# First stage's result turned by VectorE into four buffers, V weighed in 64x32 tiles, and the projection's weight turned by VectorE

## The diff under test

- First stage: the sum is turned by VectorE's transpose (within 32x32 squares) straight into one of four buffers; TensorE's transposes and ScalarE's copies of it are gone. It is stored by rows of squares, and the phases Q, K and V load it in four transfers that put the squares in place, as F did before. The freed PSUM bank becomes a fourth one for the turned weight blocks.
- From the third pass on, the low part of every second x tile is computed by GpSimd.
- The layer norm weights and biases are loaded by rows of 32 and turned once by VectorE.
- Attention: V is kept as 64x32 tiles, not block-diagonal; each matmul of 128x64 becomes two of 64x32. The turned probabilities have four buffers; their third and fourth groups are turned ahead of all the weighing, and the weighing is in two halves.
- The projection's weight is turned by VectorE in phase V, and loaded by squares.

```diff
-    cT_d = dram("cT_d", True)
+    cT_d = dram("cT_d", False)
...
-        cT_sb = sb("cT_sb", [P, 2, OB, P], F32, cond)
...
+        cT_sb = sb("cT_sb", [P, 4, QO], F32, cond)
...
-        v_bd = sb("v_bd", [P, 2, HEADS // 2, 2 * DH], F32, attn)
-        pT_sb = sb("pT_sb", [P, 2, 4, P], F32, attn)
+        v_heads = sb("v_heads", [P, 2, HEADS // 2, DH], F32, attn)
+        pT_sb = sb("pT_sb", [P, 4, 4, P], F32, attn)
...
-            return (xps[0], xps[1], wps[1])[g % 3]
+            return (xps[0], xps[1], wps[1], wps[0])[g % 4]
...
-                with nc.allow_non_contiguous_dma(reason="layer norm weights by square"):
-                    for a in range(NB):
-                        sp.dma_start(ln_cols[a * SQ:(a + 1) * SQ, n, :],
-                                     (q_w, q_b, k_w, k_b)[n].rearrange("(m j) -> j m", j=SQ)).then_inc(cols_in, 16)
+                for a in range(NB):
+                    sp.dma_start(ln_raw[a * SQ:(a + 1) * SQ, n, :],
+                                 (q_w, q_b, k_w, k_b)[n].rearrange("(m j) -> m j", j=SQ)).then_inc(cols_in, 16)
...
-                sp.wait_ge(xs_lo_ready, i - 2)
+                sp.wait_ge(xs_lo_ready[1 - i % 2], (i - 3) // 2 + 1)
...
-                sp.wait_ge(cT_ready[u], c_tiles(i) + 2)
-                sp.dma_start(cT_d[t, :, OB * q:OB * q + OB, :], cT_sb[:, u, :, :]).then_inc(cT_stored[u], 16)
+                sp.wait_ge(c_turned[u], c_tiles(i) + 2)
+                sp.dma_start(cT_d[t, :, QO * q:QO * (q + 1)], cT_sb[:, t % 4, :]).then_inc(cT_stored[t % 4], 16)
...
-                if i == STEPS - 8:
-                    for w in range(2):
-                        load_act(Q, w, 0, w)
+                if 0 <= i - (STEPS - 10) < 2 * NB:
+                    load_first(*divmod(i - (STEPS - 10), NB))
...
-                elif p == O:
-                    for g in range(4):
-                        src = w_out.rearrange("n (c g d) -> n g c d", g=4, d=DH)[bass.ds(b * P, P), g, :, :]
-                        sp.dma_start(w_raw[:, g * KC * DH:(g + 1) * KC * DH].rearrange("p (c d) -> p c d", d=DH), src).then_inc(w_loaded, 16)
...
-                if p == Q and isinstance(t, int) and t < 2:
-                    sp.wait_ge(x_turned, 2 * NT)
-                    sp.wait_ge(cT_stored[u], 16 * (PAIRS * (QUARTERS - 1) + 1) + 1)
...
-                if p == F:
-                    load_squares(act_raw[:, u, :, :].rearrange("p k n -> p (k n)"), turned_tile(tr_d[O], t), act_loaded[u])
+                if p in (Q, K, V, F):
+                    load_squares(act_raw[:, u, :, :].rearrange("p k n -> p (k n)"), turned_tile(act_src[p], t), act_loaded[u])
...
+            def load_first(t, b):
+
+                if b == 0:
+                    sp.wait_ge(x_turned, 2 * NT)
+                    sp.wait_ge(cT_stored[t], 16 * (NT // 4 * (QUARTERS - 1) + 1) + 1)
+                dst = act_raw[b * SQ:(b + 1) * SQ, t, :, :].rearrange("i k (a j) -> i k a j", a=NB)
+                sp.dma_start(dst, turned_tile(cT_d, t)[b]).then_inc(act_loaded[t], 16)
...
-                if g >= 3:
-                    pe.wait_ge(wc_lo_ready, g - 2)
+                if g >= 4:
+                    pe.wait_ge(wc_lo_ready, g - 3)
...
-            def turn_c(i):
-
-                u = i % 2
-                pe.wait_ge(c_ready[u], c_tiles(i) + 1)
-                pe.wait_ge(cT_ready[u], c_tiles(i) + 1)
-                pe.wait_ge(cT_ready[1 - u], c_tiles(i) + u + 1)
-                for ob in range(OB):
-                    last = nc.tensor.transpose(wps[0][:, u * QO + ob * P:u * QO + (ob + 1) * P], c_sum[:, u, ob * P:(ob + 1) * P], ident[:, :])
-                last.then_inc(c_turned[u], 1)
...
-            over_steps(step, turn_c)
+            over_steps(step, nothing)
...
-                    if p == Q and isinstance(t, int) and t == 0 and c == 1:
-                        turn_c(STEPS - 2)
-                        turn_c(STEPS - 1)
...
-                if p == V or isinstance(b, int) and b == KC:
+                if isinstance(b, int) and b == KC:
                     turn_w(p + 1, b)
 
             def tail(p, t, i, u):
                 if p == V:
+                    turn_probs(t, 2)
+                    turn_probs(t, 3)
                     pe.wait_ge(v_spread, t + 1)
-
                     pe.wait_ge(tr_ready[1 - u], uses(V, i + u) + 1)
 
-                    def weigh_v(g):
-                        pe.wait_ge(pT_ready[g % 2], 2 * t + g // 2 + 2)
+                    def weigh_v(half):
+                        for w in range(2):
+                            pe.wait_ge(pT_ready[w], 2 * t + half + 2)
+                        pe.sem_inc(weigh_begun, 1)
                         for s in range(2):
                             for n in range(4):
-                                hp = 4 * g + n
-                                col = hp // 2 % 4 * P + s * S
-                                last = nc.tensor.matmul(xps[2 + hp // 8][S * (hp % 2):S * (hp % 2) + S, col:col + S],
-                                                        v_bd[:, s, hp, :], pT_sb[:, g % 2, n, s * S:(s + 1) * S], start=True, stop=True)
-                        last.then_inc(pT_used[g % 2] if g < 3 else turned[u], 1)
-
-                    for g in range(4):
-                        if g > 0 and g < 3:
-                            turn_probs(t, g + 1)
-                        weigh_v(g)
+                                for g, two in ((2 * half, 0), (2 * half + 1, 1), (2 * half + 1, 0), (2 * half, 1)):
+                                    rows = slice(two * S, (two + 1) * S)
+                                    last = nc.tensor.matmul(xps[2 + two][DH * g:DH * g + DH, n * P + s * S:n * P + s * S + S],
+                                                            v_heads[rows, s, 4 * g + n, :], pT_sb[rows, g, n, s * S:(s + 1) * S], start=True, stop=True)
+                        return last
+
+                    weigh_v(0)
+                    weigh_v(1).then_inc(turned[u], 1)
...
-            def copy_c(i):
-
-                u = i % 2
-                act.wait_ge(c_turned[u], c_tiles(i) + 2)
-                act.wait_ge(cT_stored[u], 16 * c_tiles(i) + 1)
-                nc.scalar.activation(cT_sb[:, u, :, :].rearrange("p o n -> p (o n)"), wps[0][:, u * QO:(u + 1) * QO], ACT.Copy).then_inc(cT_ready[u], 1)
...
-                if g >= 2:
-                    act.wait_ge(pT_used[g % 2], (2 * t if g % 2 == 0 else t) + 2)
-                elif g == 0:
-                    act.wait_ge(pT_used[0], 2 * t + 1)
-                elif not (isinstance(t, int) and t == 0):
+                if g == 0 and not (isinstance(t, int) and t == 0):
                     act.wait_ge(turned[1 - u], uses(V, i + u) + 1)
-                nc.scalar.activation(pT_sb[:, g % 2, :, :].rearrange("p a n -> p (a n)"), xps[g % 2][:, :], ACT.Copy).then_inc(pT_ready[g % 2], 1)
+                nc.scalar.activation(pT_sb[:, g, :, :].rearrange("p a n -> p (a n)"), xps[g % 2][:, :], ACT.Copy).then_inc(pT_ready[g % 2], 1)
...
-                    last = nc.scalar.activation(tr_sb[:, 1, 4 * h:4 * h + 4, :].rearrange("p k n -> p (k n)"), xps[2 + h][:, :], ACT.Copy)
+                    last = nc.scalar.activation(tr_sb[:, 1, :, :].rearrange("p (k two) n -> p two k n", two=2)[:, h, :, :],
+                                                xps[2 + h][:, :].rearrange("p (k n) -> p k n", k=HC), ACT.Copy)
...
-                    pairs = v_bd[:, s, :, :].rearrange("p (g m) d -> p g m d", g=4)
+                    pairs = v_heads[:, s, :, :].rearrange("p (g m) d -> p g m d", g=4)
                     for two in range(2):
-                        last = nc.scalar.activation(pairs[two * S:(two + 1) * S, :, :, two * DH:(two + 1) * DH],
+                        last = nc.scalar.activation(pairs[two * S:(two + 1) * S, :, :, :],
...
-            over_steps(step, copy_c)
-            for i in range(STEPS - 2, STEPS):
-                copy_c(i)
+            over_steps(step, nothing)
+            act.wait_ge(c_summed, 2 * STEPS)
...
+                if i >= 2 * NT and u:
+                    return
...
-                nc.vector.tensor_tensor(x_st[:, i % 3, :, :, 1, :], src, x_st[:, i % 3, :, :, 0, :].bitcast(F32), ALU.subtract).then_inc(xs_lo_ready, 1)
+                nc.vector.tensor_tensor(x_st[:, i % 3, :, :, 1, :], src, x_st[:, i % 3, :, :, 0, :].bitcast(F32), ALU.subtract).then_inc(xs_lo_ready[u], 1)
...
+            def turn_c(i):
+
+                u = i % 2
+                dve.wait_ge(c_ready[u], c_tiles(i) + 1)
+                r = place(i)[2] % 4
+                dve.wait_ge(cT_stored[r], 16 * (c_tiles(i) // 2) + 1)
+                nc.vector.transpose(cT_sb[:, r, :], c_sum[:, u, :]).then_inc(c_turned[u], 1)
...
+                if i >= 2 and place(i - 2)[1]:
+                    turn_c(i - 2)
...
+                if i == 4 * NT:
+                    dve.wait_ge(cols_in, 64 * NB)
```

(89 more changed lines are left out.)

## What the kernel has to compute

```python
def _L0_cond_ref(x, weight, adapter_ids):          # first stage, 8 experts
    return jnp.einsum('bsi,boi->bso', x, weight[adapter_ids])

def _L0_attn_ref(hidden_states, w_qkv, q_ln_w, q_ln_b, k_ln_w, k_ln_b, w_out):
    qkv = jnp.clip(jnp.einsum('bsd,ed->bse', hidden_states, w_qkv), -8.0, 8.0)
    q, k, v = jnp.split(qkv, 3, axis=-1)
    q = _layer_norm(q, q_ln_w, q_ln_b)
    k = _layer_norm(k, k_ln_w, k_ln_b)
    # ... per head: scores + alibi bias, causal mask, softmax
    attn = jnp.einsum('bhqk,bkhd->bqhd', probs, v).reshape(B, S, D)
    return jnp.einsum('bsd,ed->bse', attn, w_out)

x = x + attn_ref(cond_ref(x, L0_cond_weight, itok_B_3_7), ...)
x = x + ffn_ref(cond2_ref(x, itok_B_6_15, ...), ...)   # LoRA layer, gated LoRA layer
return x
```

## The kernel as it stood

| | before |
|---|---|
| median of 3 runs | 1622.51 us |
| profiled execution, its time / its span | 1621.11 / 1619.3 us |
| TensorE busy | 1576.5 us (97%) |
| VectorE busy | 1043.6 us (64%) |
| ScalarE / GpSimd busy | 570.0 / 386.0 us |
| DMA packets, those under 512 B | 495106, 415260 |
| mean granted TensorE clock | 0.996 |
| share of the chain that ended last | TensorE 88%; DMA of cT_sb to cT_d 1.3%; issuing at L388 1.0% |

### Its profile

One profiled execution on the slowest core, in us unless ns is written; L12 is line 12 of the kernel. 1 busy time (PEld: TensorE's weight loads), 2 busy tenths in 40 slices (PEclk: granted clock), 3 DMA queues, 4 the chain that ended last, 5 costly groups with the idle time before them and its releaser, 6 DMA issues.

```text
span 1619.3 us, 33907 instructions
## 1 busy us (share of the span) xinstructions
PE 1576.5 (97%) x11562; PEld 1394.4 (86%) x11562; DVE 1043.6 (64%) x1810; ACT 570.0 (35%) x1005; POOL 386.0 (24%) x266
## 2 busy tenths in 40 slices
PE   7999799999999999999999999999999999999998
PEld 6999799998777778777888888878888999999998
DVE  6878688885988988898777778653333332333333
ACT  5766577764111111111555555531111112111110
POOL 0020212213221542121333343321222222111110
PEclk9999899999999999999999999999999999999999
DMA  8886776764344344444766655456555555455542
GB/s 288 256 294 222 170 235 221 236 211 137 98 124 130 91 123 111 130 104 120 153 127 126 125 117 118 106 160 178 168 168 138 116 150 97 99 127 127 115 118 82
DMA packets 495106, 243.50 MB, mean 150 GB/s; under 512 B 415260, under 2 KB 431644, under 8 KB 494500
## 3 DMA queue, kind: packets, MB, share of 16 engines
q1 hardware_dynamic: 495012, 242.22, 56.8%
HBM read 178.95 MB, written 63.20 MB: 150 GB/s over the span
## 4 chain that ended last, share of the span: by engine, by line
PE 88%; DVE 3%; DMA 3%; SPq 2%; issue 2%; ACT 1%; POOL 0%; DVEq 0%; ACTq 0%
PE acc L825 56%; PE acc L701 13%; PE wps L825 7%; PE xps L810 2%; PE xps L918 2%; PE xps L799 2%; PE xps L680 2%; DMA cT_d<-cT_sb 1%; SPq L388 1%; DMA x_in<-in_x 1%; PE wps L680 1%; PE acc L898 1%; DVE tr_sb L1318 1%; PE wps L690 1%; PE xps L671 1%
## 5 line engine op out<-in xcount | busy, mean ns | idle before, releaser
L825 PE MATMUL acc<-w_hi,act_hi 128*128 128x512 f32 (+2 forms) x1280 | 497.5, 389 | 9.6 <-DVE nat L1293 5.2
L825 PE MATMUL acc<-w_hi,act_lo 128*128 128x512 f32 (+2 forms) x1280 | 491.8, 384 | 0.0
L825 PE MATMUL acc<-w_lo,act_hi 128*128 128x512 f32 (+2 forms) x1280 | 490.5, 383 | 0.0
L1487 POOL TENSOR_TENSOR act_lo<-act_raw,act_hi 128x1024 fp32r<-128x1024 f32 x91 | 230.3, 2531 | 688.4 <-ACT act_hi L1008 688.4
L701 PE MATMUL acc<-wc,x_st 128*128 x2048 | 308.3, 297 | 1.8 <-DVE wc L1158 1.1
L825 PEld LDWEIGHTS acc<-w_hi,act_hi 128*128 128x128 f32 x1280 | 240.8, 188 | 64.6 <-DVE nat L1293 9.0
L825 PEld LDWEIGHTS acc<-w_hi,act_lo 128*128 128x128 f32 x1280 | 240.9, 188 | 46.4
L825 PEld LDWEIGHTS acc<-w_lo,act_hi 128*128 128x128 f32 x1280 | 241.0, 188 | 43.6
L701 PEld LDWEIGHTS acc<-wc,x_st 128*128 128x128 f32 x2048 | 268.7, 190 | 8.2 <-issue 3.9
L1481 POOL TENSOR_TENSOR c_sum<-c_sum,c_part 128x256 f32<-128x256 f32 x64 | 64.6, 1009 | 320.3 <-DVE c_sum L1187 320.3
L1318 DVE TENSOR_TENSOR tr_sb<-tr_sb,ln_cols 128x1024 f32<-128x1024 f32 x64 | 128.8, 2013 | 2.2
(11 more groups left out here) (151 smaller groups left out, 2239.7 us busy)
## 6 DMA issues: line engine op xcount, KB each, us to landing
wc_raw<-in_L_cond_weight SPq DMA_DIRECT2D x128, 256.0 KB, 4.3
x_tr<-xT_d SPq DMA_DIRECT2D x96, 256.0 KB, 3.6
act_raw<-cT_d SPq DMA_DIRECT2D x48, 512.0 KB, 4.0
gl_st<-g_d SPq DMA_DIRECT2D x64, 136.5 KB, 2.7
x_in<-in_x SPq DMA_DIRECT2D x32, 256.0 KB, 4.4
xT_d<-x_tr SPq DMA_DIRECT2D x32, 256.0 KB, 3.7
cT_d<-cT_sb SPq DMA_DIRECT2D x64, 128.0 KB, 3.7
w_raw<-in_L_attn_w_qkv SPq DMA_DIRECT2D x64, 128.0 KB
```

What stands on the lines that cost most here:

```text
L825: last = nc.tensor.matmul(dst, a[:, u, k, :], w[:, k, cols], start=(k == 0 and n == 0), stop=(close and k == KC - 1 and n == 2))
L1487: nc.gpsimd.tensor_tensor(act_lo[:, u, :, :], act_raw[:, u, :, :], act_hi[:, u, :, :].bitcast(F32), ALU.subtract).then_inc(act_lo_ready[u], 1)
```

## Forecast, written ahead of the run

The prediction took TensorE, busy 97% of the span, to bound the kernel. Its terms summed as 1622.5 - 28 + 14 - 3 = 1605.5 us; it predicted 1604 us, range 1587 to 1619.

## On the chip

Change in run time: +0.29%.

The changed kernel took 1629.31 us against 1625.71 us of the kernel before (medians of 16 runs each); the ratio is 1.0029, 95% interval 1.0015 to 1.0043. It is slower by 0.3%, where 1.1% faster was forecast. Against the 1622.5 us from which the prediction started, that is 6.8 us more; the two profiled spans differ by 6.1 us (1625.4 and 1619.3 us).

What follows compares the result with a forecast made beforehand.

Steps and rivals of the forecast that it cites:

- TensorE bounds the kernel, only its work and idle time count: Whole kernel: TensorE is busy 97% of the span, so only its work and its idle time count.
- 128 transposes gone from the first stage save 16 us: First stage: 128 TensorE transposes go; eight such issue in 1.02 us, so about 16 us are saved.
- Row-wise loading of the layer norm columns saves 8 us of idleness and 4 us of clock: First stage, 163 to 197 us: row-wise loads and four store buffers remove about 8 us idleness, 4 us lost clock.
- forecast at -28: First stage: transposes gone, less idleness and less lost clock together give -28 us.
- Q and K: 0, as the reloads are fetched over a tile ahead: Q and K phases: reloads in 128-byte pieces cost the queue more but are fetched over a tile ahead; 0 us.
- V: +14 - 3 us: V phase: +14 us net from longer tails, 8 us of transposes saved included; -3 us from small tiles in other tiles.
- The tail: V, seven tiles with a projection weight block: the tail after the products grows from 5.2 to about 7.2 us.
- The small tiles: V phase: smaller tiles should issue as fast as those of the scores; other tiles save 0.3 us each, -3 us.

## Looking back

### Why the prediction was wrong

The main cause of the measured outcome is one choice of order on ScalarE. In seven of the sixteen V tiles it takes the projection's weight block, which VectorE now turns late, ahead of the copies of the turned probabilities. TensorE waits 16.7 us in all for these copies and then runs at half clock after five of the seven waits. With the copies put first and nothing else altered, the kernel took 1602.2 us instead of 1629.3. Of these 27 us (29 by the ratios) the waits are 16.7 and the half clock 7 to 8; the last 2 to 5 are not assigned. That turns a change that is worth 1.5% into a loss of 0.3%.

The prediction had foreseen these waits. It failed because it counted 16 us for transposes that are worth half or less, and put nothing down for the half clock after a wait and for the reloads.

Point by point:

- "TensorE bounds the kernel, only its work and idle time count": held as to idleness, not as to work, as the next point shows.
- "128 transposes gone from the first stage save 16 us" was the largest failed step. The price, 128 ns, was right for a transpose in V, where eight issue in 1.02 us, and it was carried to a stage where the work beside it shrinks to make room. With the layer norm columns loaded element by element again, all the other changes of the stage had brought its end from 385.6 to 381.9 us: 3.7 us for transposes, four buffers, a fourth bank and GpSimd's share together. In the third quarter of the stage, at full clock and with no waits of TensorE, 32 transposes less saved 1.7 us, where the price gives 4.1. And 92 transposes put back, for whose result nobody waits, made the stage end no later (370.8 and 371.9 us).
- "Row-wise loading of the layer norm columns saves 8 us of idleness and 4 us of clock" held: putting the element-wise load back cost 10 us in the stage and 11 to 13 us in all. It is most of the first stage's 16.5 us. So the stage was forecast at -28 and gave -16.5 us.
- "Q and K: 0, as the reloads are fetched over a tile ahead" was off by 4 us. It had looked for harm from 128-byte pieces, and they did none: with 183,000 fewer small packets the time did not change (1603.6 and 1602.2 us). The Trainium skill, "DMA: Bandwidth & Descriptors", Specifications, gives 512 B as the least size for the full rate. The trace agrees so far that the share of busy DMA engines in Q and K is 0.56 with pieces and 0.43 with long rows at the same 111 GB/s; it cost no time here. What it overlooked is that a tile now takes four transfers instead of one, and that the queue issues them one behind the other, in 3.23 us instead of 0.43, ahead of the loads of k. Those were issued 2.3 us later against K's last products, and with 1.03 us of transposes gone from TensorE just there, TensorE waited 3.3 us at V's start. This is read from the two traces; no run with one transfer a tile was made. The rest is clock: it fell three times in Q and K, for 3.4 us each, and once before. With the nine useless matmuls in V, a kernel whose Q and K are the same, it did not fall there at all, and Q and K took 381.9 us, 0.3 more than before, with a wait for k of 4.0 us. So part of the 4 us is chance.
- "V: +14 - 3 us" had the mechanism of the wait right, step by step: the turning waits for the clips, ScalarE copies the block first, then the probabilities. The tail was forecast at 7.2 us and took 7.0 (809.5 to 816.5 us), and V lost 18.9 us instead of 11. The missing 7 to 8 us are the half clock: with nine useless matmuls in the wait, which left ScalarE's copies as late as they were, the clock stayed at 1.00 after each wait, V lost 11.5 us, and the kernel took 1621.2 us. The prediction priced the wait and not what it does to the clock, although the kernel before showed that very thing, a clock of 0.85 in the stretch where TensorE was idle 8.4 of 34 us. The Trainium skill, "TensorE: Matmul & The Clock Gate", Part 1, says that the clock falls to 1.2 GHz when TensorE has been idle. The trace agrees as to the level, 0.54 in the window after an idle stretch of 2.5 us, but waits of 1.9 and 2.4 us in two others of the seven tiles left the clock whole.
- The small tiles issue as fast as forecast, in 1.83 us per 128 instructions where the scores take 1.90 us, and with ScalarE's order changed the clock stayed at 1.00 over 280 us of V with all of them in place. They are not quite free of harm: see the gaps in the last section.

The sum as measured is 1622.5 - 16.5 + 4.3 + 18.9 - 0.5 = 1628.7 us, beside 1629.3 us. Of the 24 us between the forecast sum of 1605.5 us and the result, 11.5 lie in the first stage, 8 in V and 4 in Q and K. That the kernel with ScalarE's order changed took 1602.2 us, close to the 1604 us forecast for the change as it was, is luck: it lacks the 14 us that the forecast had for the longer tails.

### What to carry to other kernels

Price an instruction that you take off the busiest engine by two stretches of the same stage that differ in it, not by its duration or by its spacing in another stage: where the work beside it shrinks to make room, it is worth less, here under half. When work is moved to an engine that gets to it late, look at every in-order engine behind it and at what else that engine has queued: the remedy here was not to move the work back but to let the ready copies go first. Count a wait of a few microseconds on TensorE for more than itself, as the clock may fall after it. And when one transfer becomes several, count the time to issue them for whatever stands behind them in the queue.

### What was not expected of the hardware

- The clock can fall after idle stretches as short as 1.8 us (at Q's start) and stays at about half for 3.4, 7 or 10 us. Whether it falls is not settled by the wait's length: seven waits of 1.9 to 2.5 us in V were followed by five falls, and 1.8 us at Q's start by a fall in the changed kernel and by none with ScalarE's order changed. That this cost only 7 to 8 us for five falls, and not half of some 34 us, fits with VectorE's softmax setting part of the pace in that time, which was argued and not measured.
- Gaps of up to 1.75 us appeared in the middle of long runs of very small matmuls (128 instructions of weighing followed by 128 of scores), at no fixed instruction, with nothing in the profile that the engine waited for. Such "issue" time ahead of the scores was 2.7 us in six places in the kernel before, and in the kernels with 64x32 tiles 5.2 us (nine places) to 10.4 us (fifteen). After some of them the clock fell too (at 783 us with the projection's weight turned by TensorE, at 1049 us with the useless matmuls). Apart from V's start and the seven waits, the seven traces with 64x32 tiles have none to four falls in V, and the trace of the kernel before has none. The time of an execution goes with its mean clock: the shortest of the changed kernel took 1624.4 us at 0.986 and the longest 1639.1 us at 0.979. What makes the gaps was not tried.
